# A macaron layer on one core: six stages in one block, the second attention and experts on the first ones' semaphores, and the first row scales between the statistics

## The chip, the cores and the metric

The program runs on one core of one Trainium2 chip. Its engines are TensorE (PE), VectorE (DVE), ScalarE (ACT), GpSimd (POOL) and SyncE (SP), which here only issues transfers. Each engine runs its own list of instructions in order, and waits for the others at semaphores. The metric is the device time of one execution in microseconds (us). The trace's span, from the first to the last instruction of the program, is a little shorter.

## What is computed

A macaron layer over 4 sequences of 1024 rows of 128 columns, in float32:

```python
x = x + 0.5 * ffn(layernorm(x))
x = x + linear_attention(layernorm(x))
x = x + 0.5 * ffn(layernorm(x))

def ffn(x):                       # S = 4 sequences are the attention's positions
    y = layer_norm(x + mha(x), g1, be1)          # 4 heads of 32, softmax over the 4 positions
    return layer_norm(y + moe(y), g2, be2)       # top-1 of 8 experts, 128 -> 512 -> 128

def linear_attention(x):          # 16 heads of 8, rope, relu, causal cumulative sums, output projection
    ...
```

Both `ffn` calls use the same weights. All biases and gains are drawn at random, so none can be left out.

## The kernel before

The 4096 rows are 32 tiles of 128 rows. There are six stages, in this order: **load** (`load_phase`), **attention 1**, **experts 1**, **linear attention**, **attention 2**, **experts 2**. Attention and experts are each one function that is called twice. Attention runs over NJ = 8 steps, each with one tile of all S = 4 sequences (4 x 128 rows), as a pipeline of some 20 small stages per engine; the order in which an engine issues them is written out by hand (`DVE_ORDER`, `ACT_ORDER`, ...). At its end it has sorted the rows by expert into the DRAM tensor `rows_sorted` with indirect transfers from POOL. Experts runs over SLOTS = 39 slots of 128 sorted rows; POOL scatters each slot's result to `rows_x` (the layer's x after the first ffn) or to `out`, again with one indirect transfer a slot (line 792).

A helper, `in_one_block`, puts a list of phases into one block: each engine's part of the block is the phases' code for it, one behind the other. Before the change there are two blocks. The first holds load, attention 1 and experts 1, the second linear attention, attention 2 and experts 2. What stands between two blocks is this: POOL waits for the last scatters (line 797), then every engine comes to a barrier, to which POOL comes with a DRAIN instruction (line 140); then POOL clears the block's semaphores (line 166), and there is a second barrier (line 167). The second block starts with SP's loads of `rows_x` (line 972). The same sequence stands behind the second block, at the program's end.

In the load phase ACT issues the transfers of `const` (identity, masks and small tables), `early` (the attention's weights) and `wide` (three rows, spread over the partitions), and SP those of x, tile by tile, in eight transfers. DVE takes the statistics of each tile: four `bn_stats` (line 205) and four `bn_aggr` (line 210). The `bn_aggr` of a tile stand behind the `bn_stats` of the next one. Behind all eight tiles DVE makes six small copies and products from `const` and `wide` (lines 215 to 222), and only then comes its part of attention 1.

The first thing that attention needs are a scale and a shift for each row. ACT makes the scale (`a_rstd`, an Ln and an Exp, lines 549 and 551) and DVE the shift (`a_nmr`, `means(k)`, line 365), in three portions of the eight tiles: tile 0, tile 1, tiles 2 to 7. With both, ACT normalises a tile into `a_n` (line 562). Then TensorE turns it (644), ACT copies it to `a_nT` (570), TensorE makes the queries (650) and keys (655), ACT copies the queries to `a_qT` (575), and DVE makes `products` (`a_prod`, line 377).

ACT's part of attention 1 begins with a wait for `early` and for the first write of `be2h` (a memset at the start), then the load of its function table (544). POOL's begins with a wait for the second write of `be2h`, DVE's last step of the load phase.

## Time and profile before

| | us |
|---|---|
| median of 3 runs | 609.9 (609.62 to 610.15) |
| the profiled execution | 609.58 |
| its span | 607.4 |
| so around the span | 2.2 |

| engine | busy us | share of the span |
|---|---|---|
| PE | 476.0 | 78% |
| DVE | 440.4 | 73% |
| ACT | 363.2 | 60% |
| POOL | 301.4 | 50% |

The stages lie in the span as follows: load and attention 1 to about 127 us, experts 1 to 224, the stretch between the blocks to 231.5, linear attention to 390, attention 2 to about 503, experts 2 to 600, and the end of the program to 607.4. No engine is busy enough over the whole span to bound it, so what counts is which engine a stage waits for. Times in the views are counted from the start of the span. "Busy" leaves out waits, register and semaphore instructions, and drains.

### The profile page before, as it was taken

The page shows a single profiled execution, that of the slowest core. Times are in us where ns is not written, and L with a number is a line of the kernel's source. Part 1 is how long each engine was busy: PE and PEld are TensorE (multiplying, and loading weights), DVE is VectorE, ACT ScalarE, POOL GpSimd, SP SyncE. Part 2 cuts the span into 40 slices and gives each one's busy share as a digit, 9 for nine tenths or more (in the row PEclk, how much of TensorE's full clock was granted, in tenths as well). Part 3 has the DMA queues.
Part 4 walks back from the last instruction along what each step waited for, and adds up shares of the span by engine and source line. Part 5 has one row for each costly group of instructions (what it writes and reads, how often), then busy time and mean ns, then how long its engine had stood idle before and what let it go on. Part 6 is the DMA issues. An engine that isn't in the chain of part 4 may idle for free.

```text
span 607.4 us, 13999 instructions
## 1 busy us (share of the span) xinstructions
PE 476.0 (78%) x3568; PEld 377.9 (62%) x3568; DVE 440.4 (73%) x1464; ACT 363.2 (60%) x1134; POOL 301.4 (50%) x306
## 2 busy tenths in 40 slices
PE   2589987389889934799999999578987639969990
PEld 2267665179889932365655666336866538969990
DVE  5379996528587852399999999639999533859692
ACT  1447665238688822576767775444875525869871
POOL 0322575613344441799898899023175560425442
PEclk9999999679999975699999999759999859999996
DMA  9800111273333114000000000000011245324210
GB/s 274 320 1 2 44 64 65 92 201 95 78 89 90 32 32 138 1 2 2 1 1 1 3 1 2 1 0 1 3 62 48 73 155 151 98 63 106 68 32 22
DMA packets 26876, 38.16 MB, mean 63 GB/s; under 512 B 4160, under 2 KB 22464, under 8 KB 26272
## 3 DMA queue, kind: packets, MB, share of 16 engines
q1 hardware_dynamic: 20800, 22.64, 13.2%
q0 software_dynamic: 5568, 13.64, 6.4%
q10 hardware_dynamic: 432, 0.99, 0.5%
q8 instruction: 32, 0.52, 0.4%
q14 instruction: 44, 0.36, 0.2%
HBM read 23.63 MB, written 16.69 MB: 66 GB/s over the span
## 4 chain that ended last, share of the span: by engine, by line
PE 30%; DVE 12%; issue 9%; ACT 5%; DMA 2%; ACTq 1%; SPq 1%; DVEq 1%; POOL 0%; POOLq 0%
PE e_h L851 4%; PE e_o L862 4%; PE la_bank_qkv L1219 3%; PE la_bank_sumB L1210 2%; PE la_bank_sumA L1210 2%; DVE a_prod L377 2%; DVE la_prod L1011 2%; PE la_bank_sumC L1210 2%; PE la_bank_cross L1246 2%; PE a_bank L650 1%; PE la_bank_out L1257 1%; PE a_bank L655 1%; DVE e_hb L878 1%; PE a_bank L710 1%; ACT la_rc L1145 1%
## 5 line engine op out<-in xcount | busy, mean ns | idle before, releaser
L349 POOL DMA_INDIRECT rows_sorted<-w_rows,a_where x64 | 62.2, 971 | 56.9 <-DVE a_where L503 42.2
L851 PE MATMUL e_h<-e_yT,e_w 128*128 128x128 f32 x624 | 83.2, 276 | 5.4 <-DVE e_hb L878 5.4
L862 PE MATMUL e_o<-w_w,e_hT 128*128 x624 | 82.6, 275 | 0.0
L851 PEld LDWEIGHTS e_h<-e_yT,e_w 128*128 128x128 f32 x624 | 75.8, 192 | 6.3 <-issue 6.2
L862 PEld LDWEIGHTS e_o<-w_w,e_hT 128*128 128x128 f32 x624 | 75.8, 192 | 0.0
L1096 POOL TENSOR_TENSOR la_kv<-la_relu,w_values 128x1152 f32<-128x1152 f32 x32 | 69.5, 2174 | 8.9 <-ACT la_relu L1163 8.9
L878 DVE TENSOR_TENSOR e_hb<-e_h,w_late 128x512 f32<-128x512 f32 x78 | 53.9, 691 | 22.9 <-PE e_h L851 22.7
L792 POOL DMA_INDIRECT out<-e_out,e_rows x39 | 37.4, 959 | 61.7 <-DVE e_out L914 60.8
L792 POOL DMA_INDIRECT rows_x<-e_out,e_rows x39 | 37.4, 959 | 61.4 <-DVE e_out L914 60.5
L335 POOL TENSOR_TENSOR w_rows<-a_n,w_wide 128x512 f32<-128x512 f32 x16 | 20.4, 1274 | 84.2 <-ACT a_n L562 84.0
L808 ACT ACTIVATE e_w<-w_w 128x512 f32 x78 | 48.0, 616 | 12.7 <-issue 11.5
L377 DVE SCALAR_TENSOR_TENSOR a_prod<-a_bank,w_early,a_qT 128x512 f32<-128x512 f32 x64 | 43.5, 742 | 13.4 <-PE a_bank L655 12.9
L819 ACT ACTIVATE e_hT<-e_hb 128x512 f32<-128x512 f32 x78 | 48.8, 626 | 7.0 <-DVE e_hb L878 3.6
L813 ACT ACTIVATE e_yT<-e_turn,w_early 128x128 f32<-128x128 f32 x78 | 35.1, 450 | 18.4 <-PE e_turn L843 17.6
L914 DVE SCALAR_TENSOR_TENSOR e_out<-e_zg,e_rstd,e_rows 128x128 f32<-128x128 f32 x78 | 27.3, 350 | 22.8 <-ACT e_rstd L829 16.8
L1022 DVE TENSOR_REDUCE la_sums<-la_prod 128x144 f32<-128x1152 f32 x32 | 43.3, 1353 | 0.3
L423 DVE TENSOR_TENSOR a_weighted<-a_bank,a_att 128x512 f32<-128x512 f32 x64 | 42.0, 680 | 1.5 <-PE a_bank L661 1.5
L1078 POOL TENSOR_TENSOR la_rs<-la_qk,w_const 128x128 f32<-128x128 f32 x64 | 32.7, 533 | 19.1 <-ACT la_qk L1137 19.1
L710 PE MATMUL a_bank<-w_const,a_weighted 128*128 128x128 f32 x256 | 35.1, 275 | 6.9 <-DVE a_weighted L423 6.7
L710 PEld LDWEIGHTS a_bank<-w_const,a_weighted 128*128 128x128 f32 x256 | 28.9, 140 | 16.0 <-DVE a_weighted L423 10.2
L824 ACT ACTIVATE e_log<-e_moments,w_eps 128x1 f32<-128x1 f32 x78 | 22.3, 286 | 23.3 <-DVE e_moments L901 13.4
L906 DVE SCALAR_TENSOR_TENSOR e_zg<-e_a,e_moments,w_g2h 128x128 f32<-128x128 f32 x78 | 26.7, 342 | 11.2 <-issue 11.2
(155 smaller groups left out, 1226.0 us busy)
## 6 DMA issues: line engine op xcount, KB each, us to landing
e_rows<-rows_sorted SPq DMA_DIRECT2D x78, 130.0 KB, 2.3
w_w<-in_w SPq DMA_DIRECT2D x2, 2048.0 KB, 13.1
rows_sorted<-in_tails SPq DMA_DIRECT2D x16, 130.0 KB, 3.4
w_rows<-in_x SPq DMA_DIRECT2D x8, 256.0 KB, 4.9
w_rows<-rows_x SPq DMA_DIRECT2D x8, 256.0 KB, 4.9
rows_sorted<-w_rows,a_where POOLq DMA_INDIRECT x64
rows_sorted<-in_tails SPq DMA_DIRECT2D x1, 910.0 KB, 6.0
rows_x<-e_out,e_rows POOLq DMA_INDIRECT x39, 2.3
```

What stands on the lines that cost most here:

```text
L349: pool.indirect_dma_start(dram["sorted"], bass.IndirectOffsetOnAxis(ap=where[:, j * S + s:j * S + s + 1], axis=0), rows[:, s, j, :], None) ...
L377: dve.scalar_tensor_tensor(prod[u][:, s * SB:(s + 1) * SB].rearrange("p (t b) -> p t b", t=S), pk[:, :].rearrange("p (t b) -> p t b", t=S) ...
L423: dve.tensor_tensor(weighted[:, s * SB:(s + 1) * SB].rearrange("p (g d) -> p g d", d=HD1), pv[:, :].rearrange("p (g d) -> p g d", d=HD1), ...
L710: last = pe.matmul(pO[:, s * P:(s + 1) * P], weighted[:, s * SB + t * P:s * SB + (t + 1) * P], ident, is_transpose=True, start=(t == 0), s ...
L792: pool.indirect_dma_start(dst, bass.IndirectOffsetOnAxis(ap=row[:, 2 * D:2 * D + 1].bitcast(I32), axis=0), out[u][:, :], None).then_inc(se ...
L808: act.activation(w1[u % 2][:, :], w["w1"][:, bass.ds(e * DF, DF)], ACT.Copy).then_inc(sem["w1"], 1)
L819: act.activation(hT[u % 2][:, :], hb[u % 2][:, :], ACT.Relu).then_inc(sem["hT"], 1)
L851: last = pe.matmul(pH[u % 2][:, k * P:(k + 1) * P], w1[u % 2][:, k * P:(k + 1) * P], yT[u % 4][:, :], start=True, stop=True)
L862: last = pe.matmul(pO[u % 2][:, 0:D], hT[u % 2][:, k * P:(k + 1) * P], w["w2"][:, bass.ds(e * DF + k * D, D)], start=False, stop=(k == NC ...
L878: dve.tensor_tensor(hb[u % 2][:, :].rearrange("p (k b) -> p k b", k=NC), pH[u % 2][:, :].rearrange("p (k b) -> p k b", k=NC), bcast_last(w ...
L1022: dve.tensor_reduce(sums[t % 2][:, :], prod[t % 2][:, :].rearrange("p (g d) -> p g d", d=HD2), AX.X, ALU.add)\
L1096: pool.tensor_tensor(kv[t % 4][:, :].rearrange("p (h m d) -> p h m d", m=HM, d=HD2), k.unsqueeze(2).to_broadcast(size), bcast_last(values[ ...
```

## The change

1. **One block.** All six phases stand in one block. The two barriers, the drain and the clearing of semaphores between experts 1 and linear attention are gone. In their place SP waits, ahead of its loads of `rows_x`, for the eight semaphores of experts 1's scatters (`written`), and DVE waits for the first of these loads ahead of its first memset in linear attention.
2. **Semaphores used twice.** One block with a set of semaphores for each phase would need more than there are. Attention 2 and experts 2 take the semaphores of attention 1 and experts 1, and `Names.at` adds to each count what the first use left there.
3. **The block's end.** The block is made with `no_gpsimd_drain=True`: POOL comes to its barrier without a DRAIN. The barrier behind the clearing of the semaphores is gone too. The clearing itself is the same instruction pair as before, a DRAIN and a range clear on POOL, now over 150 numbers where the last one before had 139.
4. **The first scales between the statistics.** DVE aggregates a tile right behind its own `bn_stats`, and `means(0)` stands behind tile 1, `means(1)` behind tile 4. The portions are four: tile 0, tile 1, tiles 2 and 3, tiles 4 to 7. This holds in attention 2 too, but for the place of the first two.
5. **Less to wait for at the start.** `const` is loaded in two parts, the identity and the head masks first and the rest behind `wide`. The waits for `early` stand where the weights are first used, ACT loads its function table ahead of its waits, POOL's first product waits for `wide` alone, and its first sum for `be2h`.

In the diff, of the many lines that only change `sem["x"]` to `sem.at("x", ...)` one stands for all.

```diff
-CONST_PARTS = [("ident", P), ("upto", P), ("before", P), ("ones", P), ("heads", S * 32), ("slot", SLOTS), ("rank", E),
+CONST_PARTS = [("ident", P), ("heads", S * 32), ("upto", P), ("before", P), ("ones", P), ("slot", SLOTS), ("rank", E),
...
-def after(engine, semaphore, count):
+def after(engine, sem, name, count):
...
+    if count > 0:
+        engine.wait_ge(*sem.at(name, count))
...
+    def at(self, name, count):
+        return self.of[name], self.before.get(name, 0) + count
+    def again(self, counts):
+        other = Names(None, "", "")
+        other.of, other.before = self.of, counts
+        return other
...
-    with nc.Block() as block:
+    with nc.Block(no_gpsimd_drain=True) as block:
...
-    nc.clear_and_free_semaphores([semaphore for phase in phases for semaphore in phase["sem"].of.values()])
-    nc.all_engine_barrier()
+    nc.clear_and_free_semaphores(list({semaphore.num: semaphore for phase in phases
+                                       for semaphore in phase["sem"].of.values()}.values()))
...
-            act.dma_start(w["const"][:, :], dram["const"]).then_inc(sem["const"], 16)
+            act.dma_start(w["const"][:, 0:FIRST_WIDTH], dram["const"][:, 0:FIRST_WIDTH]).then_inc(sem["first"], 16)
             act.dma_start(w["early"][:, :], dram["early"]).then_inc(sem["early"], 16)
             act.dma_start(w["wide"][:, :], dram["wide"].partition_broadcast(P)).then_inc(sem["wide"], 16)
+            act.dma_start(w["const"][:, FIRST_WIDTH:], dram["const"][:, FIRST_WIDTH:]).then_inc(sem["const"], 16)
...
+                dve.wait_ge(*sem.at("stats", S * (j + 1)))
+                for s in range(S):
+                    g = s * NJ + j
                     dve.bn_aggr(w["moments"][:, g * 2:(g + 1) * 2], stats[:, g * 6:(g + 1) * 6])\
                        .then_inc(sem["moments"], 1)
+                if j in means_after:
+                    means_after[j](dve)
...
+    PORTIONS = [(0, 1), (1, 2), (2, 4), (4, NJ)]
...
-            means(0)
-            means(1)
+            for k in range(2):
+                if not means_there:
+                    means(k)(dve)
...
-                if j == 0:
-                    means(2)
+                if j in (0, 2):
+                    means(2 + j // 2)(dve)
...
-                if j < 2:
+                if j < 3:
                     logs(j + 1)
...
         def sync(sp):
+            for semaphore, count in begun:
+                sp.wait_ge(semaphore, count)
             for g in range(BATCHES):
...
+            dve.wait_ge(*sem.at("x_loaded0", 16))
             dve.memset(eps_la[:, :], EPS_LA).then_inc(sem["eps"], 1)
...
+            means_after.update({1: att1["means"](0), 4: att1["means"](1)})
...
+        in_one_block(nc, [loaded, att1, exp1, linear, att2, exp2])
```

**DVE in the load phase.** The first rows of before, where a tile's aggregates stand behind the next tile's statistics (`w_stats` are the statistics, `w_moments` means and variances):

```order
L199 MEMSET w_values 128x144 x4
L205 BN_STATS w_stats<-w_rows 128x6 [waits load_x_loaded0]
L205 BN_STATS w_stats<-w_rows 128x6 x3
L205 BN_STATS w_stats<-w_rows 128x6 [waits load_x_loaded1]
L205 BN_STATS w_stats<-w_rows 128x6 x3
L210 BN_AGGR w_moments<-w_stats 128x2 [waits load_stats]
L210 BN_AGGR w_moments<-w_stats 128x2 x3
L205 BN_STATS w_stats<-w_rows 128x6 [waits load_x_loaded2]
```

The same place in the changed kernel:

```order
L210 MEMSET w_values 128x144 x4
L215 BN_STATS w_stats<-w_rows 128x6 [waits load_x_loaded0]
L215 BN_STATS w_stats<-w_rows 128x6 x3
L219 BN_AGGR w_moments<-w_stats 128x2 [waits load_stats]
L219 BN_AGGR w_moments<-w_stats 128x2 x3
L215 BN_STATS w_stats<-w_rows 128x6 [waits load_x_loaded1]
L215 BN_STATS w_stats<-w_rows 128x6 x3
L219 BN_AGGR w_moments<-w_stats 128x2 [waits load_stats]
L219 BN_AGGR w_moments<-w_stats 128x2 x3
L344 SCALAR_TENSOR_TENSOR a_nmr<-w_moments,a_rstd 128x4 [waits att_scales]
L215 BN_STATS w_stats<-w_rows 128x6 [waits load_x_loaded2]
```

The first `a_nmr` moved from behind the whole phase to behind the second tile; every aggregate now waits for the statistics right ahead of it.

**SP between experts 1 and linear attention.** Before (the last two loads of experts 1, the branches out of one block and into the next, the loads of x, the reading of attention 2's tails):

```order
L785 ISA [waits e1_scattered6]
L785 DMA e_rows<-rows_sorted 128x260
L140 UNCONDITIONAL_BRANCH
L141 UNCONDITIONAL_BRANCH [waits barrier_Pool_Activation_PE_DVE_SP_release]
L972 DMA w_rows<-rows_x 128x4x128 x8
L321 TENSOR_LOAD w_tail [waits a1_empty]
```

Now (a semaphore's name is that of its first use):

```order
L812 ISA [waits exp_scattered6]
L812 DMA e_rows<-rows_sorted 128x260
L1005 DMA w_rows<-rows_x 128x4x128 [waits exp_scattered4,exp_scattered5,exp_scattered3,exp_scattered6,exp_scattered2,exp_scattered7,exp_scattered1,exp_scattered0]
L1005 DMA w_rows<-rows_x 128x4x128 x7
L333 TENSOR_LOAD w_tail [waits att_tail_rows]
```

The wait for a barrier's release became a wait for the scatters themselves.

**POOL at the same place.** Before (the ISA instruction of line 166 is the range clear):

```order
L792 DMA rows_x<-e_out,e_rows 6016x128 [waits e1_out] x39
L140 UNCONDITIONAL_BRANCH [waits e1_scattered4,e1_scattered5,e1_scattered3,e1_scattered6,e1_scattered2,e1_scattered7,e1_scattered1,e1_scattered0]
L166 ISA [waits barrier_Pool_Activation_PE_DVE_SP_gather]
L146 UNCONDITIONAL_BRANCH [waits barrier_Pool_Activation_PE_DVE_SP_gather]
L1078 TENSOR_TENSOR la_rs<-la_qk,w_const 128x128 [waits e1_loaded7]
```

Now:

```order
L363 TENSOR_TENSOR w_rows<-w_rows,w_be2h 128x4x128 [waits att_n]
L371 DMA rows_sorted<-w_rows,a_where 34688x260 [waits att_xb,att_z,att_where] x20
L819 DMA rows_x<-e_out,e_rows 6016x128 [waits exp_out] x39
L1112 TENSOR_TENSOR la_rs<-la_qk,w_const 128x128 [waits exp_scattered5,exp_scattered4,exp_scattered6,exp_scattered3,exp_scattered7,exp_scattered2,la_qk_sb,exp_scattered1,exp_scattered0]
L1112 TENSOR_TENSOR la_rs<-la_qk,w_const 128x128
```

Between the last scatter and the first product of linear attention nothing is left on POOL but waits.

## Rows read from the trace of the kernel before

**Rows 1.** The page's 40 slices of the span: busy tenths, granted clock in tenths.

```profile
DVE  5379996528587852399999999639999533859692
...
PEclk9999999679999975699999999759999859999996
```

**Rows 2.** Timeline, first 26 us: start us, duration us, engine, line, operation, what ended idle.

```profile
1.69 0.45 ACTq L194 DMA_DIRECT2D w_wide<-in_wide  x1
...
6.14 1.28 ACT L544 ACT_TABLE_LOAD   x1 [6.14 <-DMA w_early<-in_early]
...
8.05 0.87 DVE L205 BATCH_NORM_STATS2 w_stats<-w_rows 128x6 f32<-128x128 f32 x4 [1.84 <-DMA w_rows<-in_x]
8.85 0.36 DVE L210 BATCH_NORM_AGGREGATE w_moments<-w_stats 128x2 f32<-128x6 f32 x4
9.12 0.84 DVE L205 BATCH_NORM_STATS2 w_stats<-w_rows 128x6 f32<-128x128 f32 x4
...
10.16 0.84 DVE L205 BATCH_NORM_STATS2 w_stats<-w_rows 128x6 f32<-128x128 f32 x4
...
15.59 0.19 DVE L215 CAST w_before<-w_const 128x128 bf16<-128x128 f32 x1
...
16.34 0.15 DVE L365 SCALAR_TENSOR_TENSOR a_nmr<-w_moments,a_rstd 128x4 f32<-128x4 f32 x1
...
16.53 1.65 ACT L562 ACTIVATE a_n<-w_rows,a_nmr,a_rstd 128x128 f32<-128x128 f32 x4 [6.74 <-DVE a_nmr L365]
...
23.94 2.73 DVE L377 SCALAR_TENSOR_TENSOR a_prod<-a_bank,w_early,a_qT 128x512 f32<-128x512 f32 x4 [4.32 <-PE a_bank L655]
```

**Rows 3.** Transfers issued up to 30 us: size, median us to landing.

```profile
w_wide<-in_wide ACTq DMA_DIRECT2D x1, 192.0 KB, 6.3
```

**Rows 4.** Timeline where the second block begins.

```profile
221.77 0.95 POOL L792 DMA_INDIRECT rows_x<-e_out,e_rows  x1 [0.30 <-DMA rows_x<-e_out,e_rows]
231.56 5.59 SPq L972 DMA_DIRECT2D w_rows<-rows_x  x8
...
234.59 0.29 DVE L983 BATCH_NORM_STATS2 la_stats<-w_rows 128x6 f32<-128x128 f32 x1 [2.88 <-DMA w_rows<-rows_x]
...
234.92 0.18 DVE L990 BATCH_NORM_AGGREGATE la_moments<-la_stats 128x2 f32<-128x6 f32 x1
```

**Rows 5.** Lines 140 and 166, POOL's queue: minimum, median, maximum ns, first and last start.

```profile
L140 POOLq DRAIN  x2: 5853/5860/5866, 224.4 to 600.0; - x2
...
L166 POOLq DRAIN  x2: 212/237/262, 230.4 to 606.0; - x2
L166 POOLq EVENT_SEMAPHORE_RANGE_CLEAR  x2: 591/688/784, 230.7 to 606.3; - x2
```

**Rows 6.** The chain that ended last, its last pieces: start us, us, what.

```profile
594.85 2.26 DMA out<-e_out,e_rows
...
597.40 0.95 POOL out L792
```

**Rows 7.** Line 792 (all scatters of the experts): minimum, median, maximum ns.

```profile
L792 POOL DMA_INDIRECT rows_x<-e_out,e_rows x39: 955/957/987, 140.1 to 221.8; - x39
L792 POOL DMA_INDIRECT out<-e_out,e_rows x39: 953/957/988, 515.7 to 597.4; - x39
```

**Rows 8.** Stretches: us, busy of PE, PEld, DVE, ACT, POOL, granted clock, DMA.

```profile
218.00:224.00 6.00, 0.50 (x5) 0.31 (x3) 2.62 (x12) 1.30 (x6) 3.81 (x4) 0.66 0.14 45
224.00:231.50 7.50, 0.00 (x0) 0.00 (x0) 0.00 (x0) 0.00 (x0) 0.00 (x0) 0.50 0.00 0
36.00:96.00 60.00, 52.84 (x577) 41.54 (x578) 58.40 (x186) 38.32 (x102) 27.80 (x26) 1.00 0.09 31
```

**Rows 9.** Timeline of attention 1: queries, keys' matmuls and a portion of shifts.

```profile
26.58 0.38 DVE L365 SCALAR_TENSOR_TENSOR a_nmr<-w_moments,a_rstd 128x24 f32<-128x24 f32 x1
...
30.39 2.08 PE L650 MATMUL a_bank<-a_nT,w_early 128*128 128x512 f32 x2 [0.47 <-ACT a_nT L570]
...
39.65 1.02 PE L650 MATMUL a_bank<-a_nT,w_early 128*128 128x512 f32 x2
```

More of the change, by code:

```diff
@@ L50, in const_columns @@
     return where, at
-def after(engine, semaphore, count):
-    if isinstance(count, int) and count <= 0:
-        return
-    engine.wait_ge(semaphore, count)
+def after(engine, sem, name, count):
+    if count > 0:
+        engine.wait_ge(*sem.at(name, count))
 def apart(engine):
@@ L164, in _, with load_phase @@
                 phase["tensor"](pe)
-    nc.clear_and_free_semaphores([semaphore for phase in phases for semaphore in phase["sem"].of.values()])
-    nc.all_engine_barrier()
+    nc.clear_and_free_semaphores(list({semaphore.num: semaphore for phase in phases
+                                       for semaphore in phase["sem"].of.values()}.values()))
 def nothing(engine):
     return
-def load_phase(nc, c, w, dram):
+def load_phase(nc, c, w, dram, means_after):
     if True:
-        sem = Names(nc, "load", "x_loaded*4 const early wide be2h stats moments")
+        sem = Names(nc, "load", "x_loaded*4 first const early wide be2h stats moments")
         stats = w["stats"]
@@ L264, in bank @@
             return banks.enter_context(nc.psum_tensor(f"{tag}_{name}", [P, 512], F32))
-        sem = Names(nc, tag, "logs scales means n nb xb late tails nT nT_sb q k v q_sb products scoresT scoresT_sb "
+        sem = earlier or Names(nc, "att", "logs scales means n nb xb late tails nT nT_sb q k v q_sb products scoresT scoresT_sb "
                     "scores top shifted exps sums inv att weighted totals oT_sb proj r stats1 moments1 log1 rstd1 nmr1 "
@@ L572, in queries @@
             def queries(j, u, r):
-                act.wait_ge(sem["q"], j + 1)
-                after(act, sem["products"], S * (j - 1))
+                for semaphore, count in begun["weights"] if j == 0 else []:
+                    act.wait_ge(semaphore, count)
+                act.wait_ge(*sem.at("q", j + 1))
+                after(act, sem, "products", S * (j - 1))
                 act.activation(qT[u][:, :], pq[:, :], ACT.Identity, bias=w["bqkv"][:, 0:1]).then_inc(sem["q_sb"], 1)
             def turned_scores(j, u, r):
-                act.wait_ge(sem["scoresT"], j + 1)
@@ L757, in bank @@
             return banks.enter_context(nc.psum_tensor(f"{tag}_{name}", [P, 512], F32))
-        sem = Names(nc, tag, f"loaded*{ROWS_HELD} w1 yT yT_sb h hb hT o a stats moments log rstd zg out "
+        sem = earlier or Names(nc, "exp", f"loaded*{ROWS_HELD} w1 yT yT_sb h hb hT o a stats moments log rstd zg out "
                     "scattered*8")
+        written = [sem.at(f"scattered{u}", 16 * len(range(u, SLOTS, 8))) for u in range(8)]
         rows = some(ROWS_HELD, "rows", [P, ROW])
@@ L795, in gpsimd @@
             straight([(scatter, 0)], SLOTS, 8)
-            for u in range(8):
-                pool.wait_ge(sem[f"scattered{u}"], 16 * len(range(u, SLOTS, 8)))
+            for semaphore, count in written:
+                pool.wait_ge(semaphore, count)
         def scalar(act):
@@ L903, in centre @@
             def centre(t, u, r):
-                dve.wait_ge(sem["moments"], t + 1)
-                after(dve, sem["out"], t)
+                dve.wait_ge(*sem.at("moments", t + 1))
+                after(dve, sem, "out", t)
                 dve.scalar_tensor_tensor(zg[:, :], a[u % 2][:, :], moments[:, 0:1], w["g2h"][:, :],
@@ L1288, in macaron_kernel @@
         dram["x1"] = nc.dram_tensor("rows_x1", [N + SPARE, D], F32, kind="Internal").ap()
+        means_after = {}
         with ExitStack() as held:
-            loaded = load_phase(nc, c, w, dram)
+            loaded = load_phase(nc, c, w, dram, means_after)
             of = loaded["sem"].of
-            const, early, ready = (of["const"], 16), (of["early"], 16), (of["be2h"], 2)
-            first = attention_phase(nc, held, c, w, dram, "a1", [
+            first, early, wide, ready = (of["first"], 16), (of["early"], 16), (of["wide"], 16), \
+                (of["be2h"], 2)
+            att1 = attention_phase(nc, held, c, w, dram, "a1", None, [
                 (dram["sorted"][E * REGION:, :], dram["tails"][E * P:, :]),
```

522 lines of the change are left out of this document (267 added, 255 removed).

## The prediction

> **What bounds the kernel now.** I read the slices first [rows 1]. No engine is full over the span. VectorE is, inside the attentions (58.40 of the 60 us from 36 to 96 [rows 8]), and the slices dip at the starts and joints of stages. So I read three places in the timelines, since the change touches these three.
>
> The start: the statistics of tile 1 end at 8.05 + 0.87 = 8.92 us, yet the first shift `a_nmr` runs only at 16.34, behind all tiles and the small copies from 15.59 on, and ScalarE, idle for 6.74 us because of it, starts `a_n` at 16.53 [rows 2]. VectorE's first products start at 23.94, 7.41 us behind the start of `a_n`.
>
> The joint: POOL issues the last scatter at 221.77, and SP the first load of linear attention at 231.56 [rows 4]. A last scatter of the same kind took 2.26 us from its start to its landing [rows 6], so this one landed at 224.03. From 224.0 to 231.5 no engine is busy at all [rows 8]. What fills this stretch is in the rows of lines 140 and 166: a DRAIN of POOL of 5.87 us from 224.4, a second one of 0.21, a range clear of 0.59, and the two barriers around them [rows 5].
>
> The end: the last scatter starts at 597.40 [rows 6], lands at 599.66, and the same sequence follows (5.85 + 0.26 + 0.78 us and the barriers [rows 5]) up to the span's end at 607.4.
>
> **The change, part by part.** *The start.* Tile 1's aggregates wait for their own statistics. In linear attention, where each aggregate waits like this, it starts 0.04 us behind the end of the statistics (234.59 + 0.29 = 234.88, then 234.92 [rows 4]); in the load phase, where it waits for the tile before, 0.07 us ahead of it (8.85 against 8.92 [rows 2]). So a tile costs 0.11 us more: not 1.04 (9.12 to 10.16 [rows 2]) but 1.15. Tile 1 is then done at 8.96 + 0.36 = 9.32, `a_nmr` starts at about 9.3, and `a_n` 0.19 behind that (16.34 to 16.53): at 9.5, **7.0 earlier**. Its scale is ready by then: ScalarE's table load (1.28 us [rows 2]) no longer waits for `early`, and an Ln and an Exp fit between 6.6, when tile 0 is aggregated, and 9.3. Behind `a_n` nothing that leads to the first products is touched, so these could start at 9.5 + 7.41 = 16.9. But VectorE must first finish the load phase: six more tiles of 1.15 from 9.4 on give 16.3, and the copies to `a_nmr`'s old place take 16.34 - 15.59 = 0.75, so 17.1. The two are nearly level and VectorE is last: **-6.8 us** (23.94 to 17.1). That is the cover of the moved statistics: they lie beside ScalarE's and TensorE's work on tile 0, and each us more on VectorE there would cost a us.
>
> Two things queue on transfers there. Tile 1 must land at 8.05 as before; the bytes ahead of it are the same. The rest of `const` is issued behind `wide`, at about 1.69 + 0.45 = 2.1, and is needed at 16.3. `wide` took 6.3 us [rows 3]; twice that would still be in time, so I cost it at nothing. If it took over 14 us, VectorE would stand in front of the copies, with the products behind them. POOL's first sum now waits for `be2h` (17.1) with its second product behind it, which needs the second `a_n`; that one comes 0.6 us behind the queries' copy, near 16, and ends near 17.5. Nothing.
>
> From there on attention 1 is the same chain. It is bound by VectorE with one exception: up to 36 us TensorE's matmuls take twice their later time (two of 512 columns took 2.08 us at 30.39 and 1.02 at 39.65 [rows 9]; the granted clock in the slices does not show this first stretch, so I read it off the lengths, 1.2 against 2.4 GHz). The full level should come as many us after the first products as before; if it comes up to 3 us later, some half of that is lost. So the start's term lies between -5.3 and -7.0.
>
> *The portions.* Each attention has one portion more: 0.30 + 0.21 us of ScalarE, which is busy for 38.32 of 60 us and is hidden, and one more `a_nmr` on VectorE, which is not (58.40 of 60 [rows 8]). The one of 24 columns took 0.38, one of 4 took 0.15 [rows 2, 9]; two of 8 and 16 are then 0.4 to 0.6 together. **+0.1 to 0.2 each, +0.3 in all.**
>
> *The joint.* SP waits for the scatters' semaphores itself. The last one lands at 224.03; eight waits passed in 0.1, so the loads start at 224.15 and not at 231.56: **-7.4 us**. What comes late next is the same transfer as before, with the same 2.88 us of waiting for it [rows 4], now in full view. POOL's own code there comes later still, and VectorE's new wait for the first load is for what its next instruction needs. TensorE's clock is no gain: it had fallen already when the matmuls ended (0.66 on average from 218 to 224, then 0.50 [rows 8]), so the shorter pause ends at the same low level.
>
> *The end.* POOL's DRAIN at the barrier goes. But the clearing has a DRAIN of its own, and it stood behind the long one. Two values are possible. If 5.85 us is what the first DRAIN behind the scatters costs, the clearing's DRAIN takes it over, and what is saved is the second barrier and the short DRAIN, less a clear of 150 numbers for 139: 599.7 + 0.3 + 5.9 + 0.85 = 606.8, **-0.6 us**. If not, it stays at 0.26 and the end is 601.2, -6.2 us. I take the first: both long ones are alike (5.853 and 5.866), each stands directly behind scatters that had landed, and both short ones directly behind a DRAIN.
>
> *Two rules of the Trainium skill.* The row of line 140 shows a barrier's DRAIN of 5.86 us. The Trainium skill (VectorE: DVE Perf Modes, "The DRAIN you can't avoid") calls the drains around programs boilerplate of some 12 ns on all five engines. By it the joint would be worth 1.5 us and not 7.4, and any drain at the end nothing; the four short drains of 0.01 to 0.04 us are near it, POOL's two long ones are not. The same section says that chained VectorE operations cost no more with a semaphore between each than without. By it a tile would stay at 1.04 us, and the first products would start at 16.9, not 17.1.
>
> **Sum.** -6.8 + 0.3 - 7.4 - 0.6 = -14.5 us. The profiled execution took 609.58, so 595.1; the median of the runs is 0.3 above it: **595.4 us**.
>
> **Rivals.** (a) *The end's drain is short*: -5.6 more, **589.8**. For it: a drain in the barrier and one in the clearing are different forms of the instruction. Against it: the order long, short at both places. The Trainium skill's 12 ns (VectorE: DVE Perf Modes, "The DRAIN you can't avoid") would lead here too; the trace disagrees with it at both long drains (5.853 and 5.866 us).
> (b) *The drain counts what it drains*: before, each had 71 indirect transfers behind it (32 of attention, 39 of experts); now one has 142. 5.86 more at the end: **601.3**. Against it: a fixed price fits the equal 5.85 and 5.87 as well.
> (c) *The scales come no earlier*: the shift stands between the statistics, but tile 1 or its scale comes late, or VectorE finishes the load phase late (a transfer), and attention 1 starts as before. The joint and the end alone: 595.4 + 6.8 = **602.2**. Half of it, 597.5 to 600, is likelier than all.
> (d) *Slower*: the queue of POOL's indirect transfers is emptied by the joint's drain before. If without it POOL has to do that between scatters, at 5.86 us a time and with VectorE behind it (an `out` tile comes free only when its scatter has landed), one or two of these are covered by the gain of 14.5; from three on the kernel is slower: 595.4 + 17.6 = **613.0**. Against it: over 71 transfers in a row the longest issue was 0.99 us with a median of 0.96 [rows 7], so nothing builds up.
>
> **Chances and range.** The forecast 0.66 (its own range 594 to 597, from the start's ends and the clock), (a) 0.15, half of the start lost 0.06, (c) in full 0.05, (b) 0.05, (d) 0.03. From 589.2 to 599.5 lie the forecast, (a) and the half start: 0.87. Faster by over 0.2% (1.2 us, about what a measurement of this kernel can tell from no change): 0.96; within 0.2%: 0.01; slower: 0.03, which is (d).
>
> **What the profile after would show.** `a_n` at 9.5 and the first products at 17.1, with VectorE ending its copies just ahead of them. The first load of `rows_x` 2.4 us behind the start of the last scatter, and no DRAIN of POOL in the middle. One DRAIN of POOL at the end, in the clearing: 5.9 us for the forecast, 0.3 for (a), 11.7 for (b). Attention 1 and 2 from first products to last scatter as long as before, within 0.5 us. I would be wrong if the stages behind the start take up what it gains, for instance by a clock of TensorE that rises later.

## The result and the profile after

| | before | after |
|---|---|---|
| median, us (runs) | 610.0 (609.6 to 612.1, 4) | 590.8 (588.5 to 591.6, 4) |
| the profiled execution | 609.58 | 590.24 |
| its span | 607.4 | 588.3 |

The ratio of the runs is 0.967, with a 95% interval of 0.964 to 0.971: 19.2 us less. The forecast was 14.5 less, 595.4. Rival (a), 589.8 with a short drain at the end, is what happened; the prediction gave it a chance of 0.15.

I read the places in the order of the prediction. **The start**, timeline of the changed kernel (columns as in [rows 2], which it answers to):

```profile
5.26 0.38 DVE L219 BATCH_NORM_AGGREGATE w_moments<-w_stats 128x2 f32<-128x6 f32 x4
5.90 0.87 DVE L215 BATCH_NORM_STATS2 w_stats<-w_rows 128x6 f32<-128x128 f32 x4 [0.26 <-DMA w_rows<-in_x]
...
7.10 0.13 DVE L344 SCALAR_TENSOR_TENSOR a_nmr<-w_moments,a_rstd 128x4 f32<-128x4 f32 x1
7.26 1.65 ACT L578 ACTIVATE a_n<-w_rows,a_nmr,a_rstd 128x128 f32<-128x128 f32 x4 [0.98 <-DVE a_nmr L344]
...
9.36 0.87 DVE L215 BATCH_NORM_STATS2 w_stats<-w_rows 128x6 f32<-128x128 f32 x4 [2.13 <-DMA w_rows<-in_x]
...
10.56 0.84 DVE L215 BATCH_NORM_STATS2 w_stats<-w_rows 128x6 f32<-128x128 f32 x4
...
11.73 0.84 DVE L215 BATCH_NORM_STATS2 w_stats<-w_rows 128x6 f32<-128x128 f32 x4
...
12.70 1.91 PE L675 MATMUL a_bank<-a_nT,w_early 128*128 128x512 f32 x2
...
16.49 0.19 DVE L226 CAST w_before<-w_const 128x128 bf16<-128x128 f32 x1
...
17.24 0.74 DVE L395 SCALAR_TENSOR_TENSOR a_prod<-a_bank,w_early,a_qT 128x512 f32<-128x512 f32 x1
```

`a_n` starts at 7.26, not at 9.5, since tile 1 landed 2.15 us earlier than before (5.90 against 8.05). The keys' matmuls end at 12.70 + 1.91 = 14.61. The products still start only at 17.24, right behind VectorE's last copies. So VectorE is last, 2.6 us behind the keys and not 0.2.

**The joint and the end.** Timeline of the changed kernel where linear attention begins, which answers to [rows 4]:

```profile
215.24 0.96 POOL L819 DMA_INDIRECT rows_x<-e_out,e_rows  x1 [0.30 <-issue]
217.65 4.35 SPq L1005 DMA_DIRECT2D w_rows<-rows_x  x7
220.67 0.29 DVE L1017 BATCH_NORM_STATS2 la_stats<-w_rows 128x6 f32<-128x128 f32 x1 [6.09 <-DMA w_rows<-rows_x]
```

The loads start 2.41 us behind the start of the last scatter, where it was 9.79. At the end, all that POOL's line of the clearing shows (it answers to [rows 5]):

```profile
L176 POOLq DRAIN  x1: 282/282/282, 587.2 to 587.2; - x1
L176 POOLq EVENT_SEMAPHORE_RANGE_CLEAR  x1: 851/851/851, 587.5 to 587.5; - x1
```

One DRAIN, and 0.28 us long. The last scatter of the chain starts at 584.39 and the span ends at 588.3:

```profile
581.84 2.27 DMA out<-e_out,e_rows
584.39 0.95 POOL out L819
```

**Where the 19.1 us of span went**, from the two traces: first products 23.94 to 17.24, -6.7. Last scatter of experts 1 to first statistics of linear attention, 12.82 to 5.43, -7.4. Last scatter to the span's end, 10.0 to 3.95, -6.1. These make 20.2, and the stages between took 1.1 us more in all: attention 1 from first products to last scatter 98.6 for 99.0, from there to the end of experts 1 +0.6, linear attention +0.3, attention 2 -1.0, experts 2 100.7 for 99.1. The slices of the granted clock differ in several stages (this line answers to [rows 1]):

```profile
PEclk9699998589999985899999999659999958998998
```

All 14 traces together show how far that goes. Attention 2, from the start of VectorE's last `la_prod` in linear attention to its own last scatter, took 113.9 to 114.0 us in the eight traces with a mean granted clock of 0.83 there, 112.9 in the five with 0.84, and 112.5 in the one with 0.86. Experts 2 took 99.1 to 99.8 us in the four traces with 0.965 to 0.975, and 100.3 to 100.7 in the ten with 0.954 to 0.959. So the 1.0 us less in attention 2 and the 1.6 more in experts 2 go along with the clock and not with the change. That the clock alone makes them is not shown.

### The profile page after: what moved, and what is told of

Read it like the earlier page. It is cut to its first block, busy times and chain, and to the rows that moved or that the text cites. A ratio compares the mean times of both kernels' runs of the same rounds, so it can differ in the third digit from the quotient of the medians.

```text
span 588.3 us, 13979 instructions
## 1 busy us (share of the span) xinstructions
PE 477.4 (81%) x3568; PEld 378.8 (64%) x3568; DVE 440.7 (75%) x1466; ACT 363.2 (62%) x1138; POOL 301.1 (51%) x306
## 4 chain that ended last, share of the span: by engine, by line
PE 45%; DVE 21%; issue 15%; ACT 8%; DMA 4%; SPq 2%; ACTq 2%; DVEq 1%; POOL 1%; POOLq 0%
PE e_h L878 8%; PE e_o L889 8%; DVE a_prod L395 5%; PE la_bank_qkv L1253 3%; PE la_bank_sumB L1244 2%; PE la_bank_sumA L1244 2%; DVE la_prod L1045 2%; PE la_bank_sumC L1244 2%; PE a_bank L670 2%; DVE a_stats L458 2%; DVE e_hb L905 2%; PE la_bank_cross L1280 2%; ACTq L113 2%; PE a_bank L675 2%; PE a_bank L730 2%
## 5 line engine op out<-in xcount | busy, mean ns | idle before, releaser
L941 DVE SCALAR_TENSOR_TENSOR e_out<-e_zg,e_rstd,e_rows 128x128 f32<-128x128 f32 x78 | 27.3, 350 | 24.9 <-ACT e_rstd L856 20.2
L851 ACT ACTIVATE e_log<-e_moments,w_eps 128x1 f32<-128x1 f32 x78 | 22.3, 286 | 23.4 <-DVE e_moments L928 13.3
L1253 PE MATMUL la_bank_qkv<-w_late,la_nT 128*128 128x384 f32 x64 | 30.1, 555 | 6.3 <-ACT w_values L1187 5.6
```

The lines of the kernel that those rows point to most:

```text
L1253: pe.matmul(pQ[:, 0:3 * D], nT[:, :], w["la_wqkv"][:, :], start=True, stop=True)\
```

## The experiments

All are edits of one of the two kernels. The kernel before was run beside each group (medians 610.0, 608.7 and 610.75).

### What the drains cost: which of the two DRAINs pays

```diff
-    with nc.Block() as block:
+    with nc.Block(no_gpsimd_drain=True) as block:
```

This alone in the kernel before, both blocks. Nothing else of the change is in it.

> The kernel before, two blocks and all, with one word more: its blocks are made without POOL's DRAIN at their barriers. What is left behind the scatters is the clearing with a DRAIN of its own. Theory F (the form decides: the DRAIN of a clearing does not wait for the scatters' queue, only a plain one does): both 5.86 us go, 609.9 - 11.7 = 598.2 us, and the clearing's DRAIN stays at 0.2 to 0.3 in both places. Theory O (the order decides, which the forecast took: the first DRAIN behind scatters pays): the clearings' DRAINs become 5.9 us long and the time stays at 609.9.

Measured: 596.7 (595.6 to 597.4, 4 runs), ratio 0.978 (0.976 to 0.980). The line of the clearing, where now no other DRAIN stands ahead:

```profile
L166 POOLq DRAIN  x2: 213/236/258, 222.9 to 592.2; - x2
L166 POOLq EVENT_SEMAPHORE_RANGE_CLEAR  x2: 591/688/784, 223.1 to 592.5; - x2
```

Both are as short as in [rows 5]. The form of the instruction decides, not its place behind scatters: the reading on which the forecast's end rested falls. This one word is worth 13.3 us by the medians, two thirds of the whole gain. At their places in the trace the two drains make 11.8 of it (5.9 at the joint and 5.9 at the end), as theory F had it; the rest is no more than executions of one kernel lie apart.

The opposite edit, the plain block in the changed kernel:

> The changed kernel with POOL's plain DRAIN back at the one barrier at the end. It has 142 indirect transfers behind it, where each of before had 71. Theory F with a fixed price: a DRAIN of 5.9 us at the end, 590.8 + 5.9 = 596.7 us. Theory C (the price counts the transfers since the last one): a DRAIN of 11.7, 602.5 us. If the end of the changed kernel were short for another reason than the missing DRAIN: 590.8.

Measured: 592.3 (591.6 to 593.05, 4 runs), ratio 0.970 (0.969 to 0.972). The barrier's DRAIN came back with a third length:

```profile
L150 POOLq DRAIN  x1: 3252/3252/3252, 586.6 to 586.6; - x1
```

Neither a fixed 5.86 nor 11.7, and a time below those of both theories. So I put drains at several places of the changed kernel: at attention 1's start, behind slot 20's scatter, two behind experts 1's last, one in linear attention.

```diff
                                         out[u][:, :], None).then_inc(sem[f"scattered{u}"], 16)
+                if tag == "e1" and t == 20:
+                    pool.drain()
...
                 pool.wait_ge(semaphore, count)
+            if tag == "e1":
+                pool.drain()
+                pool.drain()
```

> The changed kernel with five plain DRAINs of POOL, one look for their lengths: (1) at the start of attention 1, ahead of all scatters; (2) in experts 1 behind slot 20's scatter, 53 scatters behind it, the last in flight; (3) behind the landing of experts 1's last scatter, 18 scatters since (2); (4) right behind (3); (5) in the tenth tile of linear attention, with no scatter since. Fixed price: 0.2, 5.9, 5.9, under 0.3, under 0.3. Price by count (5.86 for 71): 0.2, 4.4, 1.5, under 0.3, under 0.3. Any DRAIN of a busy POOL is long: (5) is 2 us or more. In time: (2) is hidden by the eight out buffers but for 0 to 4 us, (3) and (4) lie beside the loads of linear attention and cost nothing: 590.8 to 595.

Measured: 591.3 in its one run. The drains behind slot 20, the two behind experts 1, and the one in linear attention:

```profile
L824 POOLq DRAIN  x1: 6681/6681/6681, 180.0 to 180.0; - x1
```

```profile
L830 POOLq DRAIN  x1: 1524/1524/1524, 218.7 to 218.7; - x1
```

```profile
L831 POOLq DRAIN  x1: 46/46/46, 220.3 to 220.3; - x1
```

```profile
L1125 POOLq DRAIN  x1: 2994/2994/2994, 268.4 to 268.4; - x1
```

The one at attention 1's start took 0.04. The second of these four had 18 transfers since the one before it, the third none. 1.524 - 0.046 = 1.48, or 0.082 for each of 18; 71 at that price and 0.05 make 5.87, the two lengths of before. The first had 53 behind it, 4.4 by that price, and the last of them was still to land (2.27 us), together 6.67. The last, expected under 0.3 by either price, stood behind products that POOL was still working on, and tells nothing of transfers: it is the third case of the expectation, a DRAIN of a busy POOL. So the price goes by the transfers since the last DRAIN. That left the 3.252 us behind 142 open.

Comparing the starts of the 142 transfers one by one gave the next lead. The eleventh scatter of experts 2, the 114th transfer of the program, in POOL's timeline of the changed kernel, and of the kernel before:

```profile
522.22 0.96 POOL L819 DMA_INDIRECT out<-e_out,e_rows  x1 [0.92 <-DVE e_out L941]
525.53 0.97 POOL L819 DMA_INDIRECT out<-e_out,e_rows  x1 [2.36 <-issue]
529.39 0.96 POOL L819 DMA_INDIRECT out<-e_out,e_rows  x1 [2.89 <-DVE e_out L941]
```

```profile
536.95 0.96 POOL L792 DMA_INDIRECT out<-e_out,e_rows  x1 [0.92 <-DVE e_out L914]
538.82 0.97 POOL L792 DMA_INDIRECT out<-e_out,e_rows  x1 [0.92 <-DVE e_out L914]
544.23 0.96 POOL L792 DMA_INDIRECT out<-e_out,e_rows  x1 [4.44 <-DVE e_out L914]
```

POOL stood 2.36 us with nothing to wait for that the profile shows, 1.44 more than before, and the next pause was 1.55 shorter. All nine traces of the changed kernel and of its variants that have no drain on the way show 1.44 us more at this transfer; the kernel before, the first experiment and the one with placed drains do not. The first experiment is the odd one among these, since it has no plain DRAIN at all. Its 114th transfer:

```profile
529.37 0.97 POOL L792 DMA_INDIRECT out<-e_out,e_rows  x1 [0.92 <-DVE e_out L914]
```

What it has between its 71st and 72nd transfers is the clearing, with the DRAIN of 0.21 us. So something in that sequence starts the count anew as well, though it does not take the time of a plain DRAIN; which part of it was not tried. Two kernels tell what the late start hangs on. One has the plain block and a drain ahead of experts 2's first scatter:

```diff
                 pool.wait_ge(*sem.at("out", t + 1))
+                if tag == "e2" and t == 0:
+                    pool.drain()
```

> The changed kernel with a plain DRAIN at the block's end and one ahead of experts 2's first scatter, when the 103 indirect transfers before it have landed. In the changed kernel the 114th indirect transfer (the eleventh of experts 2) starts 2.36 us behind the end of the one before without waiting for any engine, where the same one took 0.92 in the kernel before; and a plain DRAIN behind all 142 took 3.25 us, which is 39 times 0.083. Theory C (each transfer leaves something behind that POOL clears up later, at 0.083 us each in a DRAIN, and of itself when there is no more room, at the 114th): the drain ahead of experts 2 takes 103 x 0.083 = 8.5 us, the one at the end 3.25, and the eleventh scatter of experts 2 starts 0.92 behind the one before. Rival (the clearing up is done while POOL is idle, and only a stage's own transfers are counted): the first takes 32 x 0.083 = 2.7. Time under C: the 590.2 + 3.5 at the end + up to 8.5 in front of experts 2: 594 to 602.

```profile
L820 POOLq DRAIN  x1: 8477/8477/8477, 501.3 to 501.3; - x1
```

```profile
L150 POOLq DRAIN  x1: 3236/3236/3236, 586.4 to 586.4; - x1
```

```profile
524.83 0.97 POOL L821 DMA_INDIRECT out<-e_out,e_rows  x1 [0.92 <-DVE e_out L943]
```

8.48 us for 103 transfers, long landed, and 3.24 for the 39 after it: theory C within 0.1 us, and the longer start is gone. The rival (2.7) falls. The time of its one run, 592.9, lies below the 594 to 602 that I expected, and tells more: 8.5 us of POOL in front of experts 2 cost nothing at the end, as POOL caught up and the last scatter started at 583.8, as in the changed kernel on the same chip.

The other has the plain block and a drain within attention 1's transfers:

```diff
                                             rows[:, s, j, :], None).then_inc(sem["scattered"], 16)
+                    if tag == "a1" and (s, j) == (3, 1):
+                        pool.drain()
```

> The changed kernel with a plain DRAIN at the block's end and one behind attention 1's eighth indirect transfer. Theory C: the longer start moves from the 114th transfer by eight, to the 122nd (the nineteenth of experts 2), the 114th starts as in the kernel before, and the drain at the end counts what is left of 134: if 103 are always cleared, 31 x 0.083 = 2.6 us. Rival (only a stage's own transfers count, or the 114th is late for a reason of experts 2): the longer start stays at the eleventh scatter of experts 2, and the drain at the end stays at 3.25. The drain behind the eighth: 8 x 0.083 + about 2 in flight = 2.9. Time: 592 to 593.

My own count was wrong here: POOL issues a step's transfers in the order 2, 3, 0, 1, so this drain stands behind the sixth, not the eighth, and theory C then asks for the 120th (the seventeenth of experts 2). POOL's timeline there, after the one at the old place:

```profile
522.10 0.97 POOL L821 DMA_INDIRECT out<-e_out,e_rows  x1 [0.92 <-DVE e_out L943]
...
535.42 0.96 POOL L821 DMA_INDIRECT out<-e_out,e_rows  x1 [0.92 <-DVE e_out L943]
538.67 1.07 POOL L821 DMA_INDIRECT out<-e_out,e_rows  x1 [2.29 <-issue]
540.04 0.95 POOL L821 DMA_INDIRECT out<-e_out,e_rows  x1 [0.30 <-issue]
```

The 114th starts in time, the 120th is the late one, by 1.37 us. The place moved by exactly the six transfers that had been drained. The drain at the end took 3.24 us again, where C with "always 103 cleared" wanted 2.6 to 2.8: here the rival's number held. The drain within attention 1 took 5.04 us and not 2.9: its record begins 2.14 us ahead of the sixth transfer's start, and from that start on it is 2.90, against 2.81 for six at 0.082, 0.05 and a landing of 2.27. The time of its one run was 590.2, below the expected 592 to 593.

### What the start is worth

The changed kernel with its start undone: `const` in one part, the old waits, aggregates behind the next tile's statistics, both first shifts behind the phase.

```diff
-                if j in means_after:
-                    means_after[j](dve)
...
-                 lambda j: (of["moments"], S * (j + 1)), True, 8)
+                 lambda j: (of["moments"], S * (j + 1)), False, 8)
```

> The changed kernel with its start as it was: const in one part, the waits for early and for the last write of be2h as before, aggregates behind the next tile's statistics, both first shifts behind the whole load phase. One block, the short drain and the four portions stay. The theory that the start is worth 6.7 us (the shift of the first products between the two traces) and that nothing behind it takes this up: 590.2 (the mean of the two medians of the changed kernel) + 6.7 = 596.9, between 596 and 598, first products at 23.9. Rival: the later stages take up a part of the gain by a lower granted clock: 593 to 595.

Measured: 595.2 (593.4 to 596.5, 4 runs), ratio 0.976 (0.972 to 0.980). The changed kernel beside it:

> The changed kernel once more, on the same chip as its three variants, as what they are compared with. 587.5 to 591.5, the spread of its runs so far, with a median of 590.2.

Measured: 590.4 (585.2 to 591.6, 6 runs), ratio 0.968 (0.964 to 0.972). So the undone start costs 4.7 us by the medians. Its 595.2 lies between my 596 to 598 and the rival's 593 to 595, and the intervals hold 6.7 too. The two traces are clearer. First products at 23.89 and 17.11, last scatter of attention 1 at 121.4 and 114.7, last scatter of the program at 590.6 and 584.4: of 6.8 us at the start 6.2 are left at the end. VectorE's rows of the undone start, at the old period of 1.04 us:

```profile
9.07 0.84 DVE L215 BATCH_NORM_STATS2 w_stats<-w_rows 128x6 f32<-128x128 f32 x4
10.11 0.84 DVE L215 BATCH_NORM_STATS2 w_stats<-w_rows 128x6 f32<-128x128 f32 x4
...
23.89 2.73 DVE L394 SCALAR_TENSOR_TENSOR a_prod<-a_bank,w_early,a_qT 128x512 f32<-128x512 f32 x4 [4.33 <-PE a_bank L674]
```

Only the split of `const` undone:

```diff
-            act.dma_start(w["const"][:, 0:FIRST_WIDTH], dram["const"][:, 0:FIRST_WIDTH]).then_inc(sem["first"], 16)
+            act.dma_start(w["const"][:, :], dram["const"]).then_inc(sem["const"], 16)
```

> The changed kernel with const loaded in one part ahead of early and wide. The theory: the split of const brings tile 1 of x in 2.15 us earlier (5.90 against 8.05), and with it a_n at 7.26; undone, tile 1 starts at 8.05 and a_n at 9.5, the 9.5 of the forecast. The time stays within 0.5 us of the changed kernel, since VectorE, whose tiles 2 to 7 waited for their transfers anyway, is the last to be ready for the first products: products at 17.1 to 17.4. Rival: the chain from a_n on (7.41 us) is level with VectorE, so that products come at 17.2 too, but with the chain last; then the keys' matmuls end at about 16.9 and not at 14.6. A time more than 1 us longer would speak against both.

Measured: 588.65 (585.9 to 589.4, 4 runs), ratio 0.965 (0.961 to 0.970).

```profile
8.58 0.87 DVE L214 BATCH_NORM_STATS2 w_stats<-w_rows 128x6 f32<-128x128 f32 x4 [1.66 <-DMA w_rows<-in_x]
9.78 0.13 DVE L343 SCALAR_TENSOR_TENSOR a_nmr<-w_moments,a_rstd 128x4 f32<-128x4 f32 x1
...
17.70 0.73 DVE L394 SCALAR_TENSOR_TENSOR a_prod<-a_bank,w_early,a_qT 128x512 f32<-128x512 f32 x1
```

The first shift is back at 9.78, and the products start at 17.70, 0.6 behind those of the changed kernel on that chip, a little out of my range: of VectorE's tiles 2 to 7 only tile 2 had waited for its transfer, so a later tile 1 moves the rest. The keys' matmuls ended at 17.24, so the chain from `a_n` is nearly level there, but the copies are still last. The split brings the first shift 2.7 us forward, and 0.6 of it reach the products. The median was even 1.8 us lower, which was outside my 0.5; the next part shows why that proves nothing for or against it.

### A version that uses the time

VectorE leaves the statistics of tiles 5 to 7 and the six copies to the gap behind its first products.

```diff
-            for j in range(NJ):
+            tiles(dve, 0, 5)
...
                 if j in (0, 2):
                     means(2 + j // 2)(dve)
+                if j == 0 and means_there:
+                    means_there(dve)
```

> The changed kernel, but VectorE leaves the statistics of tiles 5 to 7 and the six copies (4.2 us) to the time behind its first products, in which it was idle (2.70 us ahead of the first a_top). The theory that VectorE alone holds up the first products, whose keys' matmuls had ended at 14.6: products at 14.7 and not 17.24, the whole of attention 1 earlier by 2 to 2.5 us, 587.9 where the changed kernel takes 590.2. Rival: the pipe behind the first products waits for something else (TensorE's low clock at the start, which comes with the work and not with the hour): a gain under 0.7 us, 589.5 to 590.2.

Measured: 583.9 (583.1 to 589.6, 6 runs), ratio 0.959 (0.956 to 0.963), more than was expected. Its trace, which is of its slowest execution, showed less. So it was run again, on another chip, beside the changed kernel:

> The kernel with the first products ahead of the last three tiles' statistics and the copies, a second time. In its trace the first products start 2.95 us earlier (14.16 against 17.11), but from attention 1's second to its third products took 8.95 us against 7.35, with TensorE at its lower clock in both halves, and 0.7 us was left at the end; that was its slowest execution (589.6), while the median was 583.9, 6.5 below the changed kernel. If the 3 us are real and the rest is the clock's scatter: 3 us below the changed kernel on this chip (587 against 590), between 585 and 588.5. If the 6.5 are real: 583 to 584.5. If nothing is left of it: 589.5 to 590.5.

> The changed kernel beside the one with the products first, as what it is compared with: a median of 590.2 within 0.7 us, single executions between 585 and 592.

Measured: 587.1 (584.8 to 588.3, 5 runs), ratio 0.960 (0.958 to 0.962), and 588.05 (585.5 to 591.2, 6 runs), ratio 0.9625 (0.960 to 0.965). The changed kernel's median was 2 us lower than its others, outside the 0.7 that I had allowed. VectorE's products in the first and in the second execution of the new version:

```profile
14.16 2.73 DVE L402 SCALAR_TENSOR_TENSOR a_prod<-a_bank,w_early,a_qT 128x512 f32<-128x512 f32 x4 [0.92 <-PE a_bank L684]
...
24.26 2.72 DVE L402 SCALAR_TENSOR_TENSOR a_prod<-a_bank,w_early,a_qT 128x512 f32<-128x512 f32 x4 [0.39 <-PE a_bank L684]
...
33.21 1.41 DVE L402 SCALAR_TENSOR_TENSOR a_prod<-a_bank,w_early,a_qT 128x512 f32<-128x512 f32 x2 [0.70 <-PE a_bank L684]
```

```profile
14.74 2.72 DVE L402 SCALAR_TENSOR_TENSOR a_prod<-a_bank,w_early,a_qT 128x512 f32<-128x512 f32 x4 [1.95 <-PE a_bank L684]
...
25.07 2.73 DVE L402 SCALAR_TENSOR_TENSOR a_prod<-a_bank,w_early,a_qT 128x512 f32<-128x512 f32 x4 [0.63 <-PE a_bank L684]
...
32.43 2.07 DVE L402 SCALAR_TENSOR_TENSOR a_prod<-a_bank,w_early,a_qT 128x512 f32<-128x512 f32 x3
```

and the stretches of the same two (busy of PE, PEld, DVE, ACT, POOL, then the granted clock), first execution first:

```profile
18.00:27.00 9.00, 6.59 (x29) 3.54 (x21) 8.11 (x35) 3.82 (x11) 5.60 (x5) 0.66 0.97 407
27.00:36.00 9.00, 8.79 (x73) 7.17 (x73) 6.31 (x15) 3.97 (x10) 0.61 (x1) 0.81 0.07 25
```

```profile
18.00:27.00 9.00, 7.82 (x45) 4.72 (x37) 7.84 (x36) 3.83 (x11) 5.02 (x5) 1.00 0.99 414
27.00:36.00 9.00, 7.90 (x101) 6.46 (x105) 7.90 (x18) 4.21 (x10) 1.64 (x2) 1.00 0.06 20
```

The 1.00 of the second execution from 18 to 27 is not to be taken as it stands. In this trace, as in that of the kernel before, the granted clock shows 1.00 up to its first recorded rise, here at 25.8 us, and TensorE's lengths tell the level until then. The same two matmuls of 512 columns ahead of it and behind it:

```profile
21.18 2.07 PE L679 MATMUL a_bank<-a_nT,w_early 128*128 128x512 f32 x2 [0.47 <-ACT a_nT L595]
...
30.45 1.02 PE L679 MATMUL a_bank<-a_nT,w_early 128*128 128x512 f32 x2
```

So both executions had the low level (1.2 GHz) over most of the first step, which took 10.10 and 10.33 us. They part behind it, as the same 32 matmuls show in the first and in the second:

```profile
27.13 1.66 PE L703 MATMUL a_bank<-a_prod,w_const 128*32 128x128 f32 x32 [2.07 <-DVE a_prod L402]
```

```profile
27.94 1.08 PE L703 MATMUL a_bank<-a_prod,w_const 128*32 128x128 f32 x32 [1.65 <-DVE a_prod L402]
```

One program, and its second step took 8.95 us with the low level again from 27.5 to 30.9 (0.81 on average from 27 to 36), 7.36 with the full level (2.4 GHz) from 25.8 on; all other twelve traces have 7.35 or 7.36 for this step. The first execution started its products 0.6 us earlier and was 0.8 behind at the third. In the traces, the last scatter of attention 1 stands 0.7 us (first) and 2.5 us (second) ahead of the changed kernel's of the same chip, and that of the program 0.7 and 1.9. So I take some 2 us, an estimate, as what the version gives; by the medians it is 0.9 us on one chip and 6.5 on the other. It is the fastest kernel tried, but by how much is not settled.

Last, the changed kernel was also run beside the experiments on drains:

> The changed kernel itself, for the comparisons on this chip and for its spread: 590.8, single runs from 588.5 to 591.6, with the granted clock of each run going along with its time.

Measured: 589.6 (587.35 to 590.6, 4 runs), ratio 0.965 (0.962 to 0.968). One run lies below the 588.5 that I had as the lower end, and the mean granted clock of a run orders the times only roughly: 588.7 us came with 0.913, 590.6 with 0.916. With the others its four medians are 590.8, 589.6, 590.4 and 588.05.

## Why the prediction was right and where it was wrong

The number lies in the stated range because that range was drawn to take in rival (a). The forecast itself, with its own 594 to 597, missed, by one term. Rival (a) stood for 20.1 us less; the three places in the trace gave 20.2, and 1.1 us went back in stages that the prediction had unchanged, hence 590.8 and not 589.8.

- **The end (-0.6): wrong, this is the step that failed.** It measured -6.1. "I take the first: both long ones are alike, each stands directly behind scatters that had landed, and both short ones directly behind a DRAIN" was a choice between order and form from rows that bear both. The first experiment decided it: form. The other value in the prediction, -6.2, was right to 0.1 us. Of the 4.6 us by which 595.4 was too long, this term makes 5.5 and the other three 0.2 (-13.9 forecast, -14.1 at their places in the traces, with the fourth portion at nothing); the 1.1 us that the stages between took more go the other way.
- **The start (-6.8): right at -6.7, with one wrong reason and some luck.** The products were forecast at 17.1 and came at 17.24. "Tile 1 must land at 8.05 as before; the bytes ahead of it are the same" was wrong: the rest of `const` went behind `wide`, so fewer bytes were ahead, and tile 1 landed at 5.90. It changed little, since VectorE then waited 2.13 us for tile 2. The forecast had VectorE work from 8.05 on without a pause; it began 2.15 us earlier and paused 2.13, and that the two cancel is luck. With `const` in one part the products came at 17.70. The period was forecast at 1.15 us and measured 1.17, so having each group wait for the one right ahead of it does cost what the sum had. The Trainium skill's rule that a semaphore between chained operations costs nothing (VectorE: DVE Perf Modes, "The DRAIN you can't avoid") would have kept 1.04; here the trace disagrees, since undoing the order brought 1.04 back.
- **The joint (-7.4): right**, -7.4. The loads stand 2.41 us behind the last scatter's start, as forecast at 2.4. The first experiment splits it: without the drain, but with the barriers, it is -5.9, so the barriers and the clearing were 1.5. Beside POOL's two long drains the prediction named only short ones of 0.01 to 0.04 us; those of the other engines at the same barriers (line 140) took 0.13 to 0.81.
- **The portions (+0.3): too large, as far as the traces tell.** At an equal granted clock attention 2, measured as above, took 113.89 us with three portions and 113.9 to 114.0 with four (0.83), and 112.86 and 112.9 (0.84). So the fourth costs about 0.1 us or less where the sum had 0.15; no run changed the portions alone.
- **"Attention 1 and 2 as long as before, within 0.5 us"**: 98.6 for 99.0, and 1.0 shorter; the second is outside, and goes along with the granted clock.
- **Rival (b), the drain counts what it drains: right in that it counts, and held too unlikely.** "A fixed price fits the equal 5.85 and 5.87 as well" was true of the two rows. It cost nothing because the plain drain is gone. Its size was wrong too: a plain drain behind all 142 took 3.25 us, not 11.7.
- **Rival (d), POOL must empty its queue between scatters: something of the kind happens, once**, for 1.44 us instead of 5.86, and another wait beside it hid it: the scatter after it started 3.86 us later instead of 5.41. What POOL does in the 1.44 us is not shown. The argument against it, the equal lengths of 71 instructions, could not show it: the instruction itself stays at 0.97, the time is ahead of it, and only a 114th transfer meets it. Nor did [rows 7] bear it out for 71: they hold the experts' 39.
- **A clock that rises later** was named as what would make it wrong. It rose for good 11.6 us behind the first products before (at 35.5) and 11.4 behind them after (at 28.6), as the prediction had it. It took nothing systematic: 6.2 of the 6.8 us reached the end. But it sets how far one execution can be trusted.

## What to carry to other kernels

Read a wait's price from the form of the instruction as well as from its place, and where the rows bear both readings give the two equal chances. A barrier's plain drain on POOL behind many indirect transfers costs by their number, also when all have landed: where POOL waits for the last landings itself, as here, leave it out, or put it where POOL is idle, as ahead of experts 2, where 8.5 us of it were free. When a chain's start is freed, look for the engine that was level with it by a few tenths: it is the new limit, and work that it does for later can move behind the first thing that others wait for.

## What the runs showed of the hardware

**A plain DRAIN of POOL** took 0.05 us and 0.082 us for each indirect transfer since the last one (for the exception see the next paragraph): 0 in 0.046, 18 in 1.52, 39 in 3.24, 71 in 5.86, 103 in 8.48. This is its price when all have landed and POOL is idle; behind work in flight it took longer (6.68, 5.04 and 2.99 us). The DRAIN of the clearing took 0.21 to 0.29 us whatever was behind it.

**In the changed kernel, the 114th transfer since the last drain started 1.4 us late**, at the same place in the program for all clocks and chips, and six later when six had been drained. This looks like a queue with room for 113, but that is an inference. The Trainium skill (DMA: Bandwidth & Descriptors, "SWDGE vs HWDGE vs iDMA") says that software on GpSimd writes the descriptors of such transfers and appends them to rings, which could give such a limit; no run here shows a ring. The first experiment, with 71 transfers on each side of a clearing and no plain drain, did not meet the late start, so that sequence starts the count anew too. What is cleared at the late start stays open: at 0.082 us each, 1.44 us would be 17 transfers and not 103, and drains at the end took 3.24 us, the price of experts 2's 39, behind 142 transfers and behind 136 alike, where one that always clears the same number would have left fewer the second time.

**TensorE's clock made equal programs unequal.** In the four traces of the changed kernel tile 0's first matmuls started within 0.12 us of each other (8.91 to 9.03). In two of them these four took 0.66 us, at the full level, which fell at 11.1 and 11.2 us and came back at 28.2 and 28.3. In the other two they took 1.11 and 1.12, at the low level; and matmuls first ran at the full level behind 28.6 us in the profiled execution of the result and behind 25.9 in the other. The first of these two has a full stretch from 15.0 to 18.4 on record, when TensorE had nothing to do. The Trainium skill (TensorE: Matmul & The Clock Gate, "Part 1: The HAM clock gate (the "warmup" mystery)") says that the gate's observation runs free of the kernel's start, and that the moment of a change varies with it; the traces agree that it varies, by 2.7 us for the last rise here (25.9 to 28.6). The effect of one such low stretch (27.5 to 30.9 us, above) was 1.6 us, executions of one kernel lay up to 6.4 us apart (585.2 to 591.6), and its four medians up to 2.8. Differences under some 3 us can't be read from medians of four to six runs here, only from the places in the traces.
